# The expert slots in two loops by size, and another order of ScalarE's and VectorE's work in the scan

## What was changed

In the experts the set of three slots is gone: one loop runs over the large slots and a second one over the small slots, each followed by its last slot written out. The banks, semaphores and counts are laid out for one slot instead of three; the last slot no longer loads or splits chunks for a slot that doesn't exist.

In the scan, ScalarE computes the differences of the decays (`falls`, 32 Relus) among the next group's taps, multiplies the D-term (`gskip`, from GpSimd), and rounds the gated rows to their high half (`ghi`) ahead of the Silus of the next group. VectorE takes the fifth convolution before the last result, and copies the `cum` columns at the start of the group.

```diff
-            with sp.Fori(0, SETS - 1) as g:
-                set_(g, NSLOT)
-            set_(SETS - 1, LASTS)
...
+    def every_slot(eng, slot):
+        with eng.Fori(0, FULL - 1) as s:
+            slot(s, s, LARGE, LARGE)
+        slot(FULL - 1, FULL - 1, LARGE, SMALL)
+        with eng.Fori(0, SINGLES - 1) as i:
+            slot(i + FULL, i, SMALL, SMALL)
+        slot(SLOTS - 1, SINGLES - 1, SMALL, None)
...
+            def slot(s, i, kind, later):
+                turns_x, turns_a = x_turn(kind), a_turn(kind)
...
+                for c, (n, q) in enumerate(chunks):
+                    r = c % SPLIT
+                    pe.wait_ge(s_split[r], split_count(s, c))
+                    if n != "w2":
+                        up(s, kind, n, q, r)
+                    else:
+                        pe.wait_ge(s_alo, s * PAIRS + q + 1)
+                        down(s, kind, q, r)
...
@@ scan, GpSimd
-                    for n in range(NT):
...
-                        pool.tensor_tensor(out=v, in0=v, in1=bc(gskip[:, :], [P, GH, HEAD]), op=ALU.mult
-                                           ).then_inc(s_skip, 1)
@@ scan, ScalarE
+            def falls(i, n):
+                act.wait_ge(s_cum, i + 1)
+                act.wait_ge(s_L[n], 16 * i + 16)
+                for hd in range(GH):
+                    o = GH * n + hd
+                    ins = act.activation(L[n][:, hd, :], L[n][:, hd, :], ACT.Relu, scale=-1.0,
+                                         bias=gcum[:, o:o + 1])
+                ins.then_inc(s_fell, 1)
+
             def decays(i):
-                act.wait_ge(s_vec, VECTORS * i + VECTORS)
-                for n in range(NT):
-                    act.wait_ge(s_L[n], 16 * i + 16)
-                    for hd in range(GH):
...
                 for n in range(NT):
                     act.wait_ge(s_fell, NT * i + n + 1)
                     act.activation(L[n][:, :, :], L[n][:, :, :], ACT.Exp, scale=-1.0).then_inc(s_exp, 1)
...
                     last_tap(i + 1, 0)
+                    act.wait_ge(s_xdt, NT * i + NT)
+                    act.wait_ge(s_fall, (NT - 1) * i + NT - 1)
+                    for hd in range(GH):
+                        v = y[:, :, HEAD * hd:HEAD * hd + HEAD]
+                        ins = act.activation(v, v, ACT.Copy, scale=gskip[:, hd:hd + 1])
+                    ins.then_inc(s_skip, 1)
                     last_tap(i + 1, 1)
                     last_tap(i + 1, 2)
+                    falls(i + 1, 0)
                     square(0)
                     last_tap(i + 1, 3)
+                    falls(i + 1, 1)
                     square(1)
                     last_tap(i + 1, 4)
+                    falls(i + 1, 2)
                     square(2)
                     last_tap(i + 1, 5)
+                    falls(i + 1, 3)
                     square(3)
-                    for c in range(CONVS - 1):
-                        activated(i + 1, c)
                     gates(i + 1, 0)
-                    activated(i + 1, CONVS - 1)
                     gates(i + 1, 1)
                     for c in range(GC):
                         key = ("yT", c)
                         act.wait_ge(B.filled(key), B.after(i, key))
                         act.activation(ghi[:, c, :], B.bank(key)[:, :], ACT.Copy, scale=nvec[:, c:c + 1]
                                        ).then_inc(s_ghi, 1)
-                    for n in range(2, NT):
-                        gates(i + 1, n)
+                    activated(i + 1, 0)
+                    activated(i + 1, 1)
+                    gates(i + 1, 2)
+                    activated(i + 1, 2)
+                    activated(i + 1, 3)
+                    activated(i + 1, 4)
+                    gates(i + 1, 3)
+                    activated(i + 1, 5)
                     decays(i + 1)
@@ scan, VectorE
+                    dve.wait_ge(s_fell, NT * i + NT)
+                    cum_columns(i + 1)
...
                     convolve(i + 1, 3, own)
+                    convolve(i + 1, 4, own)
                     result(3)
-                    convolve(i + 1, 4, own)
                     convolve(i + 1, 5, own)
```

More of the change, by code:

```diff
@@ L35, with __init__ @@
 class Banks:
-    def __init__(self, ph, name, jobs, count):
+    def __init__(self, ph, name, jobs, count, tiles=None):
         self.at, self.nth, self.per_pass = {}, {}, [0] * count
@@ L1123, in moe_experts, with x_turn, a_turn @@
     sb, sem = ph.sb, ph.sem
-    KINDS = (SLOT // P, SLOT // P, 1)
-    NSLOT = len(KINDS)
-    LASTS = NSLOT - 1
+    LARGE, SMALL = SLOT // P, 1
+    SLOTS = FULL + SINGLES
     chunks = [(n, q) for q in range(PAIRS) for n in ("w1", "w3")] + [("w2", q) for q in range(PAIRS)]
     NCH = len(chunks)
[L1129 to L1153, removed]
+    SPLIT, AHEAD = 3, 2
+    assert NCH % SPLIT == 0
+    EACH = NCH // SPLIT
+    def x_turn(kind):
+        o = 2 * PAIRS + (kind == SMALL)
+        return {o: 0, o + 1: 1}
+    def a_turn(kind):
+        return {2 * q + 2: q for q in range(PAIRS)} if kind == SMALL else {}
+    B = Banks(ph, "up", [c for c in chunks if c[0] != "w2"], 4)
+    Y = Banks(ph, "down", [("y", t) for t in range(LARGE)], LARGE)
+    T = Banks(ph, "turn", [("x", k) for k in range(2)], 2)
+    A = Banks(ph, "hidden", [("a", q) for q in range(PAIRS)], 2, T.tiles)
+    DONE = ("y", 0)
+    raw = [sb(f"raw{r}", [P, WIDTH]) for r in range(NCH)]
     whi = [sb(f"whi{r}", [P, WIDTH], F32R) for r in range(SPLIT)]
     wlo = [sb(f"wlo{r}", [P, WIDTH], F32R) for r in range(SPLIT)]
-    xs = sb("xs", [P, SLOT // P, D])
+    xs = sb("xs", [P, LARGE, D])
     xhi = sb("xhi", [P, KD, SLOT], F32R)
@@ L1167, in moe_experts @@
         wtwo = [sb(f"wtwo{r}", [P, 2, D], F32R) for r in range(BUFS)]
-    s_raw = [sem(f"chunk_loaded{r}") for r in range(RAW)]
+    s_raw = [sem(f"chunk_loaded{r}") for r in range(NCH)]
     s_hi = [sem(f"chunk_hi_ready{r}") for r in range(SPLIT)]
-    s_split = [sem(f"chunk_split{r}", ALL // SPLIT) for r in range(SPLIT)]
-    s_down = sem("down_chunk_used", NSLOT * (PAIRS - 1))
+    s_split = [sem(f"chunk_split{r}", EACH) for r in range(SPLIT)]
+    s_down = sem("down_chunk_used", PAIRS - 1)
     s_ahi = sem("hidden_hi_ready")
@@ L1184, in moe_experts, with columns, rows @@
     s_wst = [sem(f"later_chunk_stored{r}") for r in range(BUFS)]
[L1186 to L1192, removed]
+    def columns(kind):
+        return kind * P
+    def rows(t, s, i, kind):
+        first = s * SLOT if kind == LARGE else i * P + FULL * SLOT
+        return t[bass.ds(first, kind * P), :].rearrange("(n p) c -> p n c", p=P)
     def two(t, k, cols):
@@ L1199, in halves, with at, used, hi_count @@
         return t[:, 0:PAIR * cols].rearrange("p (k t) -> p k t", k=PAIR)
[L1201 to L1205, removed]
+    def at(s, c):
+        return (s, c) if c < NCH else (s + 1, c - NCH)
+    def used(s, c):
+        n, q = chunks[c - SPLIT]
         if n != "w2":
-            return B.filled((j, n, q)), when(B, (j, n, q))
+            return B.filled((n, q)), B.after(s, (n, q))
         if q == PAIRS - 1:
[L1209 to L1221, removed]
+            return Y.filled(DONE), (Y.after if c >= SPLIT else Y.last)(s, DONE)
+        return s_down, s * (PAIRS - 1) + q + 1 + (PAIRS - 1 if c >= SPLIT else 0)
+    def hi_count(s, c):
+        return s * EACH + c // SPLIT + 1
+    def split_count(s, c):
+        return s * EACH + EACH + c // SPLIT + 1
+    def every_slot(eng, slot):
[5 more added lines that the diff above has]
+        slot(SLOTS - 1, SINGLES - 1, SMALL, None)
     ph.begin()
@@ L1226, in _, with load @@
         def _(sp):
-            def load(g, C, first):
-                sp.wait_ge(*nth(s_split, g, C - RAW, True))
-                n, q = chunks[C % NCH]
+            def load(s, c, first):
+                sp.wait_ge(s_split[c % SPLIT], split_count(s, c) - EACH)
+                n, q = chunks[c]
                 o = {"w1": 0, "w3": KD * HID, "w2": 2 * KD * HID}[n] + q * WIDTH
-                sp.dma_start(raw[C % RAW][:, :], w["experts"][bass.ds(first, P), o:o + WIDTH]
-                             ).then_inc(s_raw[C % RAW], 16)
@@ L1235, in first_row @@
[L1235 to L1255, removed]
+                sp.dma_start(raw[c][:, :], w["experts"][bass.ds(first, P), o:o + WIDTH]).then_inc(s_raw[c], 16)
@@ new lines, in first_row, with rows_of @@
+            def first_row(s):
+                return sp.value_load(wrow[0:1, bass.ds(s, 1)], min_val=0, max_val=(EXPERTS - 1) * P)
+            def rows_of(s, i, kind):
+                return sp.dma_start(xs[:, 0:kind, :], rows(sorted_x, s, i, kind)).then_inc(s_x, 16)
+            def slot(s, i, kind, later):
+                first = first_row(s)
+                for c in range(AHEAD, NCH):
+                    load(s, c, first)
+                    if c == AHEAD and later:
+                        sp.wait_ge(s_first, 2)
+                        sp.wait_ge(T.filled(("x", 1)), T.last(s, ("x", 1)))
```

(177 more changed lines are left out.)

114 lines of the change are left out of this document (20 added, 94 removed).

## The computation

```python
def ffn(x, gate_w, w1, w2, w3):                  # E = 8 experts, top 2, D = 512, M = 1792
    probs = softmax(x_flat @ gate_w)
    topk_w, topk_idx = top_k(probs, 2); topk_w /= sum(topk_w)
    rows = x_flat sorted by expert               # 4096 pairs of row and expert
    h = silu(ragged_dot(rows, w1)) * ragged_dot(rows, w3)
    return sum over k of topk_w * unsort(ragged_dot(h, w2))

def mamba(x):                                    # 64 heads of 64, 8 groups, state 128
    gate, hbc, dt = split(x @ W_in.T)
    x, B, C = split(silu(causal_conv4(hbc) + conv_b))
    dt = softplus(dt + dt_bias); A_cs = cumsum(dt * A)
    Y = (C B^T * exp(segsum)) @ (x * dt) + C @ prev_states * exp(A_cs)
    y = Y + D * x
    g = y * silu(gate)
    return (g * rsqrt(mean over a group(g * g) + eps) * norm_weight) @ W_out.T

x = x + rwkv(layernorm(x)); x = x + ffn(layernorm(x))
x = x + mamba(layernorm(x)); x = x + ffn(layernorm(x))
```

## Baseline

| | us |
|---|---|
| median of 3 runs (5856.19 to 5866.66) | 5863.89 |
| profiled execution, its time | 5865.5 |
| profiled execution, its span | 5863.8 |
| TensorE matmuls busy in the span | 5085.4 (87%) |
| VectorE busy | 3824.3 (65%) |
| ScalarE busy | 2738.6 (47%) |
| GpSimd busy | 1262.7 (22%) |

### Its profile

How to read it: one execution, slowest core, us unless ns; L and a number is a source line. 1 busy time by engine, 2 the same in 40 slices (tenths; PEclk the granted TensorE clock), 3 DMA queues, 4 the chain that set the end, 5 groups by cost and what they waited for, 6 DMA issues and landing times. The chain is left out here.

```text
span 5863.8 us, 88671 instructions
## 1 busy us (share of the span) xinstructions
PE 5085.4 (87%) x29544; PEld 4281.3 (73%) x29544; DVE 3824.3 (65%) x4845; ACT 2738.6 (47%) x4477; POOL 1262.7 (22%) x1083
## 2 busy tenths in 40 slices
PE   7888848888999993599999999999993999999996
PEld 3555447777888893477777777777773988888895
DVE  3666547888866664567767677676772656666665
ACT  1111114555555552455554555545552555555553
POOL 1222127888800002012111121121212000000002
PEclk9999978999999996799999999999996999999998
DMA  1000038989865564544454454454432655654565
GB/s 64 22 21 0 14 147 327 357 331 366 334 236 199 218 241 171 197 145 159 161 175 158 150 179 153 157 183 147 157 121 100 251 203 203 245 233 192 228 244 196
DMA packets 338784, 1082.81 MB, mean 185 GB/s; under 512 B 36113, under 2 KB 53905, under 8 KB 336881
## 3 DMA queue, kind: packets, MB, share of 16 engines
q1 hardware_dynamic: 288016, 921.60, 42.5%
q0 software_dynamic: 39808, 137.39, 6.1%
q10 hardware_dynamic: 10720, 20.45, 0.9%
HBM read 936.69 MB, written 142.61 MB: 184 GB/s over the span
## 5 line engine op out<-in xcount | busy, mean ns | idle before, releaser
L1385 DVE TENSOR_TENSOR experts_a_wlo<-experts_a_raw,experts_a_whi 128x1024 fp32r<-128x1024 f32 x485 | 748.0, 1553 | 218.7 <-ACT experts_a_whi L1319 208.7
L1385 DVE TENSOR_TENSOR experts_b_wlo<-experts_b_raw,experts_b_whi 128x1024 fp32r<-128x1024 f32 x485 | 590.4, 1224 | 280.5 <-ACT experts_b_whi L1319 268.4
L1319 ACT ACTIVATE experts_a_whi<-experts_a_raw 128x1024 fp32r<-128x1024 f32 x485 | 510.7, 1056 | 258.1 <-PE experts_a_down_bank L1453 122.3
L1319 ACT ACTIVATE experts_b_whi<-experts_b_raw 128x1024 fp32r<-128x1024 f32 x485 | 510.1, 1056 | 219.0 <-PE experts_b_down_bank L1453 112.5
L1451 PE MATMUL experts_b_up_bank<-experts_b_xhi,experts_b_whi 128*128 128x256 f32 x1792 | 515.4, 288 | 38.6 <-issue 34.4
L1451 PE MATMUL experts_a_up_bank<-experts_a_xhi,experts_a_whi 128*128 128x256 f32 x1792 | 515.5, 288 | 37.5 <-issue 31.3
L1453 PE MATMUL experts_a_up_bank<-experts_a_xhi,experts_a_wlo 128*128 128x256 f32 x1792 | 513.8, 287 | 2.2 <-issue 2.1
L1452 PE MATMUL experts_b_up_bank<-experts_b_xlo,experts_b_whi 128*128 128x256 f32 x1792 | 513.7, 287 | 0.0
L1453 PE MATMUL experts_b_up_bank<-experts_b_xhi,experts_b_wlo 128*128 128x256 f32 x1792 | 513.4, 287 | 0.0
L1452 PE MATMUL experts_a_up_bank<-experts_a_xlo,experts_a_whi 128*128 128x256 f32 x1792 | 513.3, 286 | 0.0
L2204 DVE SCALAR_TENSOR_TENSOR groups_xc<-groups_proj_bank,groups_cvec,groups_xc 128x511 f32<-128x511 f32 (+2 forms) x594 | 441.0, 747 | 38.5 <-ACT groups_xc L2112 16.0
(11 more groups left out here) (426 smaller groups left out, 12721.2 us busy)
## 6 DMA issues: line engine op xcount, KB each, us to landing
experts_a_raw<-in_experts SPq DMA_DIRECT2D x485, 512.0 KB, 15.5
experts_b_raw<-in_experts SPq DMA_DIRECT2D x485, 512.0 KB, 13.6
groups_wp<-wsplit SPq DMA_DIRECT2D x330, 512.0 KB, 3.7
wsplit<-experts_a_wtwo POOLq DMA_DIRECT2D x132, 512.0 KB, 6.9
groups_L<-cum_rows SPq DMA_DIRECT2D x128, 512.0 KB, 3.8
groups_wo<-wsplit SPq DMA_DIRECT2D x128, 512.0 KB, 5.6
experts_a_wraw<-in_wall POOLq DMA_DIRECT2D x132, 256.0 KB, 7.7
sorted_x<-route_a_zero SPq DMA_DIRECT2D x40, 256.0 KB, 7.4
```

Source lines behind the costliest of these rows:

```text
L1319: act.activation(whi[r][:, :], raw[C % RAW][:, :], ACT.Copy).then_inc(s_hi[r], 1)
L1385: return dve.tensor_tensor(out=out, in0=whole, in1=hi.bitcast(F32), op=ALU.subtract)
```

## Measured

Faster: a run takes 5.0% less time than it did.

The changed kernel takes 5570.25 us (median of 4 runs, 5556.77 to 5580.57) against 5863.57 us, a ratio of 0.950 with a 95% interval of 0.9477 to 0.9523: 293 us less. The profiled execution has a span of 5578.9 us, 284.9 us less than before.

The account below looks back on a forecast made before the run. TensorE was taken to bound both changed stages, so its waits were summed: 5864 - 130 (scan) - 65 (loop returns) - 45 (VectorE waits) - 20 (clock) + 15 (small slots), about 5620 us, between 5545 and 5705 us.

Parts of the forecast that it names:

- Scan, sized at 130 us: Scan: reordered ScalarE and VectorE work removes most of TensorE's two waits per group, about 4.1 us in 32 groups, 130 us.
- most of both waits: Scan groups: TensorE's waits for ScalarE's copy of B and VectorE's convolutions, 4.2 us together, mostly counted as gained.
- some of: Scan groups: part counted of the 1 us that matmuls at 0.63 instead of 0.39 us cost after the first wait.
- That the Relus' place decides when ScalarE copies B: Scan: 32 Relus move into ScalarE's idle time among the taps, so the copy should come in time; within the 130 us.
- That VectorE comes in time with the convolution earlier and the D-term off GpSimd: Scan: convolution before the last result, VectorE no longer sharing time with GpSimd's D-term; within the 130 us.
- Returns of the long loop, sized at 65 us: Both expert phases: issue stops at the three-slot loop's returns vanish as both new bodies are kept, 65 us.
- GpSimd beside VectorE, sized at 45 us: First expert phase: small slots come after GpSimd has finished, cutting the halves' 51 us wait for VectorE; 45 us gained.
- The clock's 20 us: Experts: shorter spells at a low clock give 20 us.
- the small slots' 15 us: Experts: seven small slots in a row, which load 11 MB each, take back 15 us.
- The four terms for the experts: Experts: loop returns 65 us, VectorE waits 45 us, low clock 20 us gained; small slots in a row 15 us lost.
- The strongest way to a slower kernel: New expert loops stop at each of 19 returns (143 us more) and the scan gains nothing: 6005 us; slower 0.04.

## Afterwards

### Why the prediction was right, and where its sizes were off

The prediction was 5620 us (5545 to 5705); the time was 5570 us. The direction and the causes held. The main cause of the measured gain is that TensorE no longer waits twice in each of the scan's 32 groups: the scan takes 173.6 us less of the 284.9 us between the two profiled spans. The expert phases give 92.9 and 40.9 us; the stages ahead of them took 27.4 us back in these two executions. Scan and experts together gave 307.4 us where 245 us had been counted. That the stages ahead, for which no term stood, took back nearly half of this difference is luck for the forecast.

**Scan, sized at 130 us, measured 173.6 us.** The step that failed is the size of this term: 4.1 us a group for "most of both waits" and "some of" a microsecond of slow matmuls, where 5.4 us was to be had. The waits went wholly: 78.2 us for ScalarE's copy of B, of which 13.1 us in the first group stayed, and 67.6 us for VectorE's convolutions, 132.7 us together, 4.1 us a group by themselves. Most of the rest is the clock, which was counted in part only. In 19 of the 32 groups of the kernel before, the granted clock fell to 0.50, 1.2 GHz, for 3.4 us just behind the wait for the copy. Here is one of them (windows of the kernel before, in the columns us, then PE, PEld, DVE, ACT, POOL, clock, DMA share, GB/s):

```profile
3007.40:3009.80 2.40, 0.37 (x4) 0.13 (x2) 1.22 (x1) 2.40 (x5) 0.00 (x0) 1.00 0.97 374
3009.90:3013.20 3.30, 3.30 (x10) 2.82 (x11) 2.75 (x3) 1.86 (x4) 2.74 (x2) 0.50 0.73 287
3013.30:3015.00 1.70, 1.70 (x8) 1.32 (x7) 1.70 (x2) 0.12 (x1) 1.70 (x3) 1.00 0.00 0
```

TensorE had been idle for 2.1 us in the first of these windows. Work at half speed takes twice its time, so half of the time at 0.50 is lost: over the whole scan that is 41.6 us in the kernel before and 9.2 us, all of it at the start, in the changed one. The difference of 32.4 us is 1.0 us a group, the whole microsecond of which the prediction took a part; TensorE's busy time for the same 9287 matmuls fell by 44.9 us. Of the 173.6 us, 8.5 us stay open. The clock doesn't fall behind every stop. With VectorE's fifth convolution alone put back behind its last result, as before, TensorE waited 1.9 us in each group for it, and the clock fell in 3 of the groups; with the Relus alone put back it waited 3.0 us for the copy of B, and the clock fell in 15. What makes the difference is not shown.

**That the Relus' place decides when ScalarE copies B** held: with the 32 Relus of the decays put back at the end of the group the scan took 113 us longer (5681.83 us in all), with 3.0 us of waiting for the copy in each group. The kernel before waited 2.1 us; ScalarE now has the D-term too, 3.31 us a group, and no longer gains time from the other wait, but which of these makes the difference was not tested.

**That VectorE comes in time with the convolution earlier and the D-term off GpSimd** held (the prediction calls this convolution the fourth; it is the fifth of six). With this convolution alone put back behind the last result, the scan took 72 us longer and the gate products waited 1.9 us a group for VectorE; with the D-term alone back on GpSimd, 50 us longer, and TensorE's weight loads waited 1.5 us a group for the scores that VectorE weights with the decays and 0.9 us for the convolutions. The prediction gave no price to the third piece, the gated halves ahead of the Silus; with the Silus alone put ahead again the scan took 73 us longer. Four pieces undone one at a time cost 113, 73, 50 and 72 us, 308 us in sum, while all of them together gained 173.6 us: in the changed kernel TensorE is busy for 1195.9 of 1200 us, and each piece alone, if missing, makes it wait again. What each piece alone would gain in the kernel before was not run, nor was the earlier copy of the `cum` columns undone.

**Returns of the long loop, sized at 65 us,** held: issue waits of 31.3 and 34.4 us at six returns each are gone. With three large slots in each iteration and nothing else altered, TensorE waited for issue again, 26.7 us in 8 returns, the two phases took 33.2 us longer, and the packets of instructions rose from 34 to 148. The Trainium skill says on the page "Advanced Engine Details and Errata", section "ISA Cache", that TensorE keeps 128 KB of instructions, in lines of 16 KB or 256 instructions. By that page a set of three slots, 1084 matmuls with as many weight loads, is an estimated 139 KB and a large slot, 428, an estimated 55 KB. The trace agrees as far as it goes: 69 packets carried 1.13 MB, 16 KB each, in 1100 us of the old loop with its six returns, and 1 packet came in 1200 us of the scan. That is 11.5 packets at each return, more than the nine lines of the estimate; for which engines they came the trace doesn't tell. Bodies between 428 and 1084 matmuls were not run, so where the limit lies is not shown.

**GpSimd beside VectorE, sized at 45 us,** held at a smaller size: waits for VectorE in the first phase fell from 61.3 to 25.6 us, 35.7 us. With the small slots first, beside GpSimd's splitting, the first phase took 112.7 us longer and the second, in which GpSimd does nothing, 15.7 us. The Trainium skill says on the page "GPSIMD Engine Reference", section "1. Specifications", that GpSimd shares its SBUF interfaces with VectorE and contends with instructions of two SBUF inputs; the subtraction is one, and it took 1487 ns on average in the first phase against 1225 ns in the second.

**The clock's 20 us and the small slots' 15 us** were both off. Around each of the twelve returns before, the clock fell to 0.50 for 3.4 to 10.2 us; half of the time at 0.50 was 26.7 and 25.2 us in the two phases before and 7.5 and 6.2 us after, 38.2 us less. The seven small slots in a row show in the second phase, where the waits for VectorE rose from 11.8 to 19.5 us, 7.7 us. The four terms for the experts came to 115 us, and the two phases gave 133.8 us; issue waits (67.5 us), waits for VectorE (35.7 less 7.7 us) and the clock (38.2 us) come to 133.7 us.

**The strongest way to a slower kernel** was a stall at every return of the new loops. It didn't happen: 0.3 us of issue waits stand in the first phase. Bodies of 428 matmuls are kept.

**Not foreseen:** the stages ahead of the experts ended 27.4 us later. The first routing started at 790.0 us in the kernel before and at 792.5 to 810.3 us in the seven other profiles, which compute the same up to there, and the changed kernel's execution is the latest of these. That is 20.3 of the 27.4 us. Up to there the clock was at 0.50 for 105 us in the kernel before and for 136 us in the changed one, and half of the difference is 15.7 us. The other 7 us lie in the routing, which took 108.2 us in the kernel before and 115.1 to 115.7 us in all seven others; its 128 gate products have a median of 256 ns before and 361 ns in the changed kernel. Why the clock was lower there stays open.

### What to carry to other kernels

Where an engine is the limit and still stops twice in an iteration, look at what stands ahead of the awaited piece in the other engines' order, and move long work of no urgency into those engines' own idle time; then look up in the granted clock whether each stop has a low clock behind it, and price it with that. When all stops are gone together, undo each piece by itself before calling one of them needless: a rearrangement that waits for nothing in the old kernel can be needed in the new one. Keep a loop's body short enough that its instructions aren't loaded again at each return, and put the work that leaves a shared engine least time where its neighbour is idle.

### What the runs showed that was not expected

A wait of only 2.1 us was followed by 3.4 us at a granted clock of 0.50 in 19 of 32 groups, while waits of 1.9 us at another place of the group, in the kernel with the fifth convolution put back, were followed by it in 3 groups. Over the scan 132.7 us of waits cost 173.6 us, 1.3 times their own length. A return of a long loop made TensorE wait 3.3 us for issue with a body of 1284 matmuls (26.7 us in 8), and 5.6 and 5.7 us with one of 1084 (33.4 and 34.4 us in six each), so the cost doesn't simply grow with the body. VectorE's subtraction of 128 by 1024 rose from 1225 ns to a median of 2238 ns where GpSimd's splitting and the small slots met, more than the mean of 1487 ns over the phase told.
